# Attention output, routing and capacity experts of a two-layer network: one block by groups of tiles, rows and results moved by scatters, and Gelu rounding moved from VectorE to ScalarE

### What is the reference?

```
# layer 0, experts: hidden = gelu(x W1 + b1); out = sum over 4 chosen experts of w * (hidden W2 + b2)
x = x + attn(...)                      # 4 heads of 64, each head divided by its root mean square, times gamma * (1 - lambda), then @ Wo.T
t = x @ subject_weight[id[b]].T + subject_bias[id[b]]        # one matrix per sequence
gates = softmax(t @ wg)                # 8 experts
expert = argmax(gates); pos = rank of the token among the tokens of its expert, in token order
keep = pos < 320                       # capacity int(1.25 * 2048 / 8)
y = relu(t @ w1[expert] + b1[expert]) @ w2[expert] + b2[expert]     # 256 -> 1024 -> 256
out = x + (gate * y if keep else 0)
```

### Which lines change?

**Rounding.** In the Gelu experts ACT makes `ehidh` after every second Gelu; DVE keeps the subtraction:

```diff
                     nc.scalar.activation(hid[:, f, :], ps[:, f // 2, (f % 2) * JOB:(f % 2 + 1) * JOB], ACT.Gelu,
                                         bias=b1[q][:, f:f + 1]).then_inc(k.e_act, 1)
+                    if f % 2:
+                        if f == 1:
+                            act.wait_ge(k.e_down, n * TILES + TILES)
+                        act.wait_ge(k.e_act, n * FB + (FB + f + 1))
+                        nc.scalar.copy(hidp[0][:, f - 1:f + 1, :], hid[:, f - 1:f + 1, :]).then_inc(k.e_dhi, 1)
...
-                    dve.wait_ge(k.e_act, n * FB + (FB + 2 * g + 2))
-                    nc.vector.tensor_copy(hi[:, f, :], hid[:, f, :]).then_inc(k.e_dhi, 1)
                     dve.wait_ge(k.e_dhi, n * PAIRS + (g + 1))
                     nc.vector.tensor_tensor(lo[:, f, :], hid[:, f, :], hi[:, f, :], ALU.subtract).then_inc(k.e_lo, 1)
```

Each list is its engine's own; they stand beside each other here for the reader only. Of the functions, the one that finds the slots (DVE), and POOL's part:

```diff
+            def place(w):
...
+                at = window(w)
+                dve.wait_ge(k.z_cum, w + 1)
+                nc.vector.tensor_copy(cnt[:, :], ps[:, SMALL, P + w * 8 * E1:P + (w + 1) * 8 * E1]).then_inc(k.z_small, 1)
...
+                for t in range(4):
+                    i = 4 * w + t
+                    then(nc.vector.tensor_tensor(base[:, i + 1, :], base[:, i, :], counted(1)[:, t, :], ALU.add))
+                then(nc.vector.tensor_tensor(rank[:, :, :], base[:, at, :], counted(0), ALU.add))
+                then(nc.vector.tensor_tensor(rank[:, :, :], rank[:, :, :], oh[:, at, :], ALU.mult))
+                then(nc.vector.tensor_reduce(slot[:, at], rank[:, :, :], AX.X, ALU.add))
...
+                then(nc.vector.tensor_copy(k.put[:, at], slot[:, at]))
+                dve.wait_ge(k.z_exp, w + 1)
+                then(nc.vector.tensor_reduce(tmp[:, at], lg[:, at, :], AX.X, ALU.add))
+                nc.vector.reciprocal(rows[:, at, GATE], tmp[:, at].unsqueeze(2)).then_inc(k.z_put, 1)
...
+            pool.wait_ge(k.s_xz, 16)
             for w in range(NW):
...
+                pool.wait_ge(k.z_put, w + 1)
+                pool.wait_ge(k.z_fe, 2 * (w + 1))
+                for i in range(4 * w, 4 * w + 4):
+                    nc.gpsimd.indirect_dma_start(out=k.xs,
+                                                 out_offset=bass.IndirectOffsetOnAxis(ap=k.put[:, i:i + 1], axis=0),
+                                                 in_=rows[:, i, :], in_offset=None, bounds_check=SLOTS - 1,
+                                                 oob_is_err=False).then_inc(k.s_put, 16)
```

```diff
+def load_slots(sp, k, e):
+    at, whole = e * CAP, 2 * P
+    sp.dma_start(k.xr[:, e % RINGX, 0:2, :], k.xs[at:at + whole, :].rearrange("(c p) r -> p c r", p=P)
+                 ).then_inc(k.s_xr[e % RINGX], 16)
+    sp.dma_start(k.xr[0:CAP - whole, e % RINGX, 2, :], k.xs[at + whole:at + CAP, :]).then_inc(k.s_xr[e % RINGX], 16)
...
+            def turn(e, f):
+                if f == 0:
+                    pe.wait_ge(k.s_xr[e % RINGX], 32 * (e // RINGX + 1))
+                if EB * e + f:
+                    pe.wait_ge(k.v_lo, EB * e + f)
+                for c, (at, m) in enumerate(CHUNKS):
+                    last = nc.tensor.transpose(ps[:, SLOT, at:at + m], k.xr[0:m, e % RINGX, c, f * P:(f + 1) * P],
+                                               k.const("ident", 0, m)[0:m])
+                last.then_inc(k.v_tr, 1)
...
                     last.then_inc(k.f_up, 1)
+                    if f in TURN_AT and e + 1 < E1:
+                        turn(e + 1, TURN_AT.index(f))
...
+                sp.wait_ge(k.s_ys[(e - 1) % 2], 16 * NC * ((e - 1) // 2 + 1))
+                load_slots(sp, k, e + 2)
                 sp.wait_ge(k.f_split, PIECES * (e + 1))
                 load_second_mixture(sp, k, e + 2)
```

**Results.** combine_phase goes. DVE adds the bias as before and then makes `y * gate + residual` from the slot's own row; POOL scatters the chunk straight to the output by the token's number. PE waits for the first of the two DVE operations only:

```diff
+                    nc.vector.tensor_tensor(y, ps[0:m, DOWN + c, 0:E], k.b2b[0:m, e, :], ALU.add).then_inc(k.f_b, 1)
+                    dve.wait_ge(k.f_b, e * NC + c + 1)
+                    nc.vector.scalar_tensor_tensor(y, y, slots[:, GATE], slots[:, RES], ALU.mult, ALU.add).then_inc(k.f_y, 1)
...
+            def give(e):
+                for c, (at, m) in enumerate(CHUNKS):
+                    pool.wait_ge(k.f_y, e * NC + c + 1)
+                    token = k.xr[0:m, e % RINGX, c, ID].bitcast(U32)
+                    nc.gpsimd.indirect_dma_start(out=k.d["out"],
+                                                 out_offset=bass.IndirectOffsetOnAxis(ap=token, axis=0),
+                                                 in_=yr[0:m, e % 2, c, :], in_offset=None, bounds_check=N - 1,
+                                                 oob_is_err=False).then_inc(k.s_ys[e % 2], 16)
+
+            pool.wait_ge(k.s_out, 16 * NW)
+            for e in range(E1):
+                if e + 1 < E1:
+                    split(e + 1)
+                give(e)
```

More of the change, by code:

```diff
@@ new lines, in read, with turn_heads @@
+            def read(writes):
+                if writes:
+                    pe.wait_ge(k.z_small, writes)
+            def turn_heads(w):
+                pe.wait_ge(k.z_sc, w + 1)
+                for f in range(EB):
+                    free("A", w, f)
+                    for j in range(4):
+                        last = nc.tensor.transpose(turned("A", w, f)[:, j * P:(j + 1) * P],
+                                                   k.att[:, 4 * w + j, f * P:(f + 1) * P], k.const("ident"))
+                    last.then_inc(k.z_A, 1)
@@ new lines, in logits @@
+            def logits(w):
+                pe.wait_ge(k.z_de, EB * (w + 1))
+                pe.wait_ge(k.s_wgt, 16)
+                read((0, 1, 3, 5)[w])
+                for t in range(4):
+                    i = 4 * w + t
+                    for j in range(EB):
+                        last = nc.tensor.matmul(ps[:, SMALL, i * E1:(i + 1) * E1], cT[:, w % 2, j, t * P:(t + 1) * P],
+                                                wgt[:, j, :], start=(j == 0), stop=(j == EB - 1), skip_group_check=True)
+                last.then_inc(k.z_lg, 1)
@@ new lines, in _ @@
+            turn_heads(0)
+            turn_heads(1)
+            attend(0)
+            turn_heads(2)
+            attend(1)
+            turn_stream(0)
+            subject(0)
+            turn_heads(3)
+            attend(2)
+            turn_stream(1)
+            subject(1)
+            logits(0)
+            turn_tokens(0)
+            attend(3)
+            turn_stream(2)
+            subject(2)
+            logits(1)
+            turn_tokens(1)
+            counts(0)
+            turn_stream(3)
@@ new lines, in scale_heads, with add @@
+            def scale_heads(w):
+                heads = k.att[:, window(w), :].rearrange("p i (h d) -> p (i h) d", h=HEADS)
+                scale = k.ms[:, window(w), :].rearrange("p i h -> p (i h)").unsqueeze(2).to_broadcast([P, 4 * HEADS, 64])
+                nc.vector.tensor_tensor(heads, heads, scale, ALU.mult).then_inc(k.z_sc, 1)
+            def add(w):
+                for i in range(4 * w, 4 * w + 4):
+                    dve.wait_ge(k.z_B, i + 1)
+                    nc.vector.tensor_tensor(rows[:, i, RES], k.X[:, i, 0:E], ps[:, SUMS + i % 2, 0:E],
+                                            ALU.add).then_inc(k.z_add, 1)
@@ new lines, in _ @@
+            scale_heads(0)
+            scale_heads(1)
+            add(0)
+            scale_heads(2)
+            add(1)
+            stream(0)
+            scale_heads(3)
+            add(2)
+            stream(1)
+            choose(0)
+            add(3)
+            stream(2)
+            choose(1)
+            place(0)
+            stream(3)
+            choose(2)
+            place(1)
+            choose(3)
+            place(2)
+            place(3)
+            dve.wait_ge(k.f_h1, PIECES // 2)
@@ L2331, in capacity_phase @@
         RING = 4
+        xsT = [sb(f"xsT{part}", [P, 2, EB, CAP], F32R) for part in "hl"]
         hid = sb("fhid", [P, RING, CAP])
@@ L2359, in _, with split @@
         def _(pool):
-            for e in range(1, E1):
+            def split(e):
                 q = e % 2
```

464 lines of the change are left out of this document (226 added, 238 removed).

### What did one profiled run look like?

How to read it: one execution, slowest core, us unless ns; L and a number is a source line. 1 busy time by engine, 2 the same in 40 slices (tenths; PEclk the granted TensorE clock), 3 DMA queues, 4 the chain that set the end, 5 groups by cost and what they waited for, 6 DMA issues and landing times. The chain is left out here.

```text
span 1590.8 us, 24738 instructions
## 1 busy us (share of the span) xinstructions
PE 1371.9 (86%) x8658; PEld 1137.0 (71%) x8659; DVE 999.9 (63%) x1799; ACT 637.3 (40%) x1315; POOL 489.6 (31%) x469
## 2 busy tenths in 40 slices
PE   8848699988998699999999999798998996819992
PEld 3435366577975489999989999457886885519992
DVE  4864889946658774664565545767787774135652
ACT  3424876553222334323323343125565561215540
POOL 1330199620000170660260402422212100045663
PEclk9977899989998699999999999999999998759996
DMA  6000000010000131120020000000000000263423
GB/s 225 0 0 1 13 1 1 0 54 1 1 1 1 53 112 47 53 85 20 0 106 0 0 0 0 27 1 1 1 1 1 1 1 0 80 244 128 176 79 114
DMA packets 25242, 64.88 MB, mean 41 GB/s; under 512 B 4354, under 2 KB 16532, under 8 KB 20242
## 3 DMA queue, kind: packets, MB, share of 16 engines
q1 hardware_dynamic: 23634, 59.85, 10.5%
q0 software_dynamic: 1536, 4.10, 0.8%
HBM read 54.07 MB, written 9.44 MB: 40 GB/s over the span
## 5 line engine op out<-in xcount | busy, mean ns | idle before, releaser
L1676 ACT ACTIVATE hT<-ps,eb 128x256 f32<-128x256 f32 x296 | 124.3, 472 | 272.2 <-PE ps L1521 272.2
L1696 DVE TENSOR_TENSOR ehidl<-hT,ehidh 128x512 fp32r<-128x512 f32 x148 | 132.7, 897 | 5.1
L1998 ACT ACTIVATE pr<-ps,nmax 128x256 f32<-128x256 f32 (+7 forms) x128 | 94.0, 738 | 102.9 <-DVE nmax L2028 102.7
L1694 DVE CAST ehidh<-hT 128x512 fp32r<-128x512 f32 x148 | 89.6, 605 | 72.6 <-ACT hT L1676 72.6
L1521 PE MATMUL ps<-kh,qz 128*128 128x512 f32 (+3 forms) x384 | 124.3, 378 | 3.4 <-ACT pr L1998 1.9
L1703 DVE SCALAR_TENSOR_TENSOR X<-ps,wE,X 128x256 f32 x74 | 35.9, 485 | 106.7 <-PE ps L1521 96.9
L1521 PE MATMUL ps<-ew_1h,ehidh 128*128 128x256 f32 x304 | 85.8, 282 | 8.6 <-DVE ehidl L1696 8.3
L2028 DVE TENSOR_REDUCE nmax<-ps 128x1 f32<-128x256 f32 (+7 forms) x128 | 91.0, 749 | 1.0 <-PE ps L1938 0.6
L1600 POOL TENSOR_TENSOR eb<-eb1s,consts 128x8 f32<-128x8 f32 x8 | 1.8, 227 | 288.7 <-PE ps L1521 282.5
L1521 PE MATMUL ps<-ew_0h,ehidh 128*128 128x256 f32 x288 | 81.4, 283 | 7.9 <-DVE ehidl L1696 7.5
L1521 PE MATMUL ps<-hTh,ew_0h 128*128 x288 | 82.4, 286 | 5.1 <-issue 5.1
(11 more groups left out here) (523 smaller groups left out, 4252.0 us busy)
## 6 DMA issues: line engine op xcount, KB each, us to landing
ew1s<-in_ew_dram SPq DMA_DIRECT2D x9, 1024.0 KB, 4.7
ew2s<-in_ew_dram SPq DMA_DIRECT2D x9, 1024.0 KB, 6.9
fw1s<-in_fw_dram SPq DMA_DIRECT2D x8, 1024.0 KB
fw2s<-in_fw_dram SPq DMA_DIRECT2D x8, 1024.0 KB
slot_rows<-zero SPq DMA_DIRECT2D x1, 2560.0 KB, 10.6
xr<-slot_rows SPq DMA_DIRECT2D x5, 512.0 KB, 6.0
xT<-in_xT_dram SPq DMA_DIRECT2D x4, 512.0 KB, 7.5
X<-in_x_dram SPq DMA_DIRECT2D x1, 2048.0 KB, 18.5
```

The lines of the kernel that those rows point to most:

```text
L1676: nc.scalar.activation(hid[:, f, :], ps[:, f // 2, (f % 2) * JOB:(f % 2 + 1) * JOB], ACT.Gelu, bias=b1[q][:, f:f + 1]).then_inc(k.e_act, 1)
L1694: nc.vector.tensor_copy(hi[:, f, :], hid[:, f, :]).then_inc(k.e_dhi, 1)
L1696: nc.vector.tensor_tensor(lo[:, f, :], hid[:, f, :], hi[:, f, :], ALU.subtract).then_inc(k.e_lo, 1)
L1998: nc.scalar.activation(pr[:, n % 3, u, 0:wide], half(n, u, wide), ACT.Exp, bias=nmax[:, n % 2, u:u + 1], accum_out=sums[:, u, n:n + 1]).th ...
```

### How fast was the old version?

| | us |
|---|---|
| median of 3 runs | 1599.75 (1597.16 to 1599.82) |
| the profiled execution, its own time | 1592.62 |
| its span, first to last instruction | 1590.8 |
| Gelu experts, stretch 557.60 to 1003.00: PE busy | 423.22 of 445.40 |
| attention's end to the first capacity matmul, 1317.30 to 1436.70: PE busy | 62.88 of 119.40 |
| capacity experts, 1436.70 to 1561.10: PE busy | 124.40 of 124.40 |
| combine, 1561.10 to 1590.80: PE busy | 0.00 of 29.70 |

### What happened to the run time?

Run time went down by 3.6%.

The changed kernel takes 1541.78 us (median of 4 runs, 1536.32 to 1542.62) where the kernel before takes 1599.09 beside it: 57.3 us less, a ratio of 0.9642 with a 95% interval of 0.9625 to 0.9659. The prediction said 1542.5 and faster.

A forecast was written before the change was run, and what follows sets the result against it. PE bounds both expert stretches; before the capacity experts stages wait for each other, and at the end only gathers and sums run. -16 - 24.7 + 6.8 - 23.3 = -57.2 us off the median gives 1542.5 us; range 1524 to 1570.

The forecast's parts named there:

- Term 1: Gelu experts: rounding cast moved from DVE to ACT removes PE's waits for DVE's `ehidl`; -16 us.
- rival (c): Gelu experts: the rounding does not pay, as ACT's groups come late in each job; +16 us, chance 0.06.
- Term 2: Attention's end to first capacity matmul: four windows of four tiles pass through one block; -24.7 us.
- Rival (a): New block: PE stays cold at half clock, first matmul later, total 1577 us, or 1560 for half; chance 0.17.
- Term 3: Capacity experts: 42 transposes move in (4.8 us) and the first expert starts cold (1.9); +6.8 us.
- rival (b): Capacity experts: POOL becomes the bound through slow scatters; +13 us, total 1556 us, chance 0.10.
- (d): Capacity experts: scatters blocked far longer, 5.1 us each, slower than before; +67 us, 1609 us, chance 0.04.
- Term 4: Last matmul to the end: first tile's sum, second pass, POOL's scatters and the close; -23.3 us.
- fill of the slots: Twice as large, moved ahead of the attention where DMA is idle: costs nothing; uncovered 2 x 10.6 us.

The follow-up runs named there:

- the repeats: The changed kernel and the kernel before, each profiled once more with one register operation added per Gelu expert: 1539.81 us and 1596.27 us.
- the doubled turns: Each of the 14 turns (transposes of slots) inside the capacity experts made twice, against the changed kernel: 1547.55 us, ratio 0.9695.
- the whole chunks: Third chunk of an expert's slots loaded and transposed as 128 rows instead of 64, against the changed kernel: 1533.95 us, ratio 0.9598.
- all together: Changed kernel with stream copy earlier, subtractions later, slot loads before barrier, PE kept warm, 128-row third chunk, no last POOL split: 1521.48 us, ratio 0.9525.

### Why was the prediction right, and where it was not?

**Term 1** was right in mechanism and too small: -16 against -18.7 and -19.5 (-19.9 with the rounding alone). It took PE's idle time, 15.8 us, as the price of the waits. A wait costs 0.26 us more, because the records are longer than their distance: 19 x 0.26 = 5. Against this stand 1.8 us of POOL's last split, which the term overlooked. ACT had the room, and rival (c) did not come: 18 loads of its table in the stretch, as before, and no wait of PE for ACT.

**Term 2** was right to 0.1 us in sum, with misses that cancel. Step by step: places of window 1 64.6 us after the attention's end (61.5 predicted and 5.7 of cold starts booked later), last scatter's end 83.2 (85.1), load 85.9 (86.5), first turn 90.6 (90.5), first matmul 94.7 (94.7). The two slow scatters cost 2.5 (2.6). The load came 2.7 us behind the last scatter, not 1.4, since a barrier now stands between (0.9 us) and the scatter lands later (0.4). The cold starts cost less than booked: 1.8 us for the first 16 transposes and 1.7 behind the 3.8 us wait, where 5.7 were booked. Not booked were 0.8 us from the end of window 1's places to POOL's first scatter behind them. Rival (a), a PE cold throughout, did not come: the clock fell to 0.50 at the start, behind the 3.8 us wait, and at the block's end, where POOL was already the bound.

**Term 3** was mis-sized: +6.8 against +11.3 to +11.6. "42 x 0.115 = 4.8 us" took the price from a row of equal transposes. A turn costs 0.62 us (0.51 for its transposes, 0.11 more until the second matmul behind them), so 14 cost 8.7 instead of 4.8; some 0.3 us of each is the 64-row chunk. The cold first expert costs 1.9 to 2.8 us, by execution, where 1.9 was booked. POOL's room was as computed: its scatters there take about 1 us, and neither rival (b) nor (d) shows, since PE never waits for `fw_l`.

**Term 4**: 7.2 us instead of 6.4, 0.8 more. The sum had the second pass (0.42 us booked, 0.48 measured), but let POOL's scatter start 0.1 us behind it; in the rows of the end it starts 0.8 us behind it, at 1533.30 after 1532.50, as it does behind the places of window 1. The close took the 2.6 us of the sum, though the rows of before, 1590.8 less 1587.9, give 2.9.

The **fill of the slots** was costed at nothing, with POOL's two small fills "under 1 us" if uncovered. They cost half a microsecond, on DVE. The derivative's TENSOR_SCALAR, 0.54 us in peace, stands until POOL's fills end, and the rest of DVE's chain behind it. From the first matmul behind the 32 transposes to the first keys lie 16.3 us now and 15.8 before, in both pairs of executions. Before and after:

```profile
1016.77 5.21 POOL L1804 MEMSET qz<- 128x6144 f32 x1
...
1018.86 3.40 DVE L1819 TENSOR_SCALAR att<-hT,zc 128x512 f32<-128x512 f32 x1
```

```profile
999.38 5.21 POOL L1810 MEMSET qz<- 128x6144 f32 x1
...
1001.47 3.91 DVE L1828 TENSOR_SCALAR att<-hT,zc 128x512 f32<-128x512 f32 x1
1004.54 0.52 POOL L1811 MEMSET fill<- 128x513 f32 x1
```

So the sum of -57.2 came out because terms 1 and 3 miss by 3.5 and 4.5 us with opposite signs: its agreement with the 57.3 us measured is luck. From the start of the Gelu experts on, the repeats differ by 55.1 us; the other 2.0 are an earlier start, by chance.

### What carries over to other kernels?

The price of a wait on a pipelined PE is how late the matmul after next starts: idle time plus some 0.26 us here, plus half clock behind it if the wait is long. The price of transposes between products is taken from their own neighbours, and one with another number of rows costs about double (0.20 us instead of 0.11 here). When a bound engine gets faster, look at which engine ends the block with it: here a split that nobody used took 4.7 us.

### What was not expected of the hardware?

A POOL MEMSET holds a DVE TENSOR_SCALAR from SBUF to SBUF until it ends (3.4 to 3.9 us for 0.54), while the TENSOR_TENSOR and the SCALAR_TENSOR_TENSOR that DVE runs ahead of it, beside the same MEMSET, take 0.71 and 0.75 us, where they take 0.69 and 0.75 elsewhere in that loop. A DVE subtraction from SBUF holds a POOL scatter (1.90 to 2.59 us for 0.97). So in these pairs the hindrance goes both ways.

The attention takes 292.5 to 293.7 us from the first keys to its end in most executions and 295.9 to 296.5 in four (with the rounding on DVE, the doubled turns, the whole chunks, all together), though none of these edits touches it. The stretch where the first 1.4 us are lost, in the changed kernel and in the one with whole chunks:

```profile
1075.80:1100.80 25.00, 21.85 (x139) 16.93 (x138) 18.85 (x44) 13.96 (x40) 6.90 (x16) 1.00 0.00 1
```

```profile
1076.60:1101.60 25.00, 21.83 (x129) 16.77 (x128) 18.49 (x44) 13.03 (x37) 6.93 (x16) 0.93 0.00 1
```

With the same work, the granted clock is 1.00 in one and 0.93 in the other; it happens twice, once per sequence. Why it falls in some executions only stays open, and no run was made for it. It is a part of the 1 to 8 us by which the shortest and the longest execution of one kernel differ.
